# Moving softmax-denominator sums of a masked attention kernel from TensorE to adding DMAs and VectorE

### Which function is being tuned?

```python
Wh = item_embs @ W;  We = entity_embs @ W            # [8192, 64] each
scores = (Wh @ a1)[:, None] + (We @ a2)[None, :]
e = where(scores > 0, scores, 0.2 * scores)
e = where(adj > 0, e, -9e15)
attention = softmax(e, axis=1)
h = elu(attention @ entity_embs + item_embs)
x = layernorm(x + h)
```

### What does the change do?

Seven constants differ. In the fifth segment the pairs 3 to 6 (tiles 33 to 40) are summed by adding DMAs in place of pair 1 (tiles 29 and 30), into the same two sums, with two late pairs of buffers. In the last segment VectorE sums the pairs 5, 6, 8 and 9 (tiles 52 to 55 and 58 to 61, seven additions) in place of 5 and 9 (three additions). ScalarE's share of first passes in the last segment falls from 0.42 to 0.3, which gives 7 tiles in place of 10 to ScalarE and 16 in place of 13 to VectorE. The joins of the numerators begin at tile 48 in place of 55, so that the last two of them come at tiles 61 and 62 and no longer behind the loop; the exponential of the scales moves ahead with them. TensorE sums the fifth segment's two sums at tile 55 in place of 49.

```diff
-ON_ACT = [0.57, 0.92, 0.9, 0.7, 0.68, 0.42]
+ON_ACT = [0.57, 0.92, 0.9, 0.7, 0.68, 0.3]
-JOIN_AT = 13
+JOIN_AT = 6
-ADDED_PAIRS = [[], [], [], [], [1], [0, 1, 2, 3, 4, 7]]
+ADDED_PAIRS = [[], [], [], [], [3, 4, 5, 6], [0, 1, 2, 3, 4, 7]]
 ACCUMULATORS = [0, 0, 0, 0, 2, 3]
-LATE_PAIRS = [0, 0, 0, 0, 0, 4]
-SUMMED_PAIRS = [[], [], [], [], [], [5, 9]]
+LATE_PAIRS = [0, 0, 0, 0, 2, 4]
+SUMMED_PAIRS = [[], [], [], [], [], [5, 6, 8, 9]]
-SUMS_UP_AT = 7
+SUMS_UP_AT = 13
```

### What did one profiled run look like?

One profiled execution on the slowest core, in us unless ns is written; L12 is line 12 of the kernel. 1 busy time (PEld: TensorE's weight loads), 2 busy tenths in 40 slices (PEclk: granted clock), 3 DMA queues, 4 the chain that ended last, 5 costly groups with the idle time before them and its releaser, 6 DMA issues.

```text
span 187.3 us, 3439 instructions; the slowest of 8 cores (184.9 to 187.3 us)
## 1 busy us (share of the span) xinstructions
PE 145.8 (78%) x1053; PEld 42.2 (23%) x1053; DVE 136.7 (73%) x266; ACT 133.6 (71%) x138; POOL 38.4 (21%) x62
## 2 busy tenths in 40 slices
PE   1404352699879977997998989989999999999800
PEld 0103201212312232222321222232223222223300
DVE  3398666675598979996899698942526449899493
ACT  3001562686899779997889979899998998883240
POOL 7996000200000000000000020000188952600000
PEclk9999999999999999999999999999999999999985
DMA  3999999999999999999999997001079999940001
GB/s 39 222 185 167 191 264 179 171 174 172 172 171 182 178 184 156 172 176 169 174 171 180 151 147 255 10 5 10 0 297 197 193 198 203 185 82 3 0 2 56
DMA packets 7020, 27.37 MB, mean 146 GB/s; under 512 B 1026, under 2 KB 1114, under 8 KB 5978
## 3 DMA queue, kind: packets, MB, share of 16 engines
q0 software_dynamic: 6048, 24.38, 72.2%
q1 hardware_dynamic: 810, 2.76, 5.7%
q10 hardware_dynamic: 144, 0.00, 0.0%
HBM read 36.49 MB, written 0.26 MB: 196 GB/s over the span
## 4 chain that ended last, share of the span: by engine, by line
PE 46%; DVE 23%; issue 13%; DMA 12%; ACT 2%; DVEq 1%; another core or an unknown queue 1%; POOL 1%; ACTq 0%; POOLq 0%
PE acc L667 21%; DMA mask<-adj 12%; PE z L640 12%; DVE largest L905 7%; PE acc_den L682 6%; DVE mask L889 4%; PE z L610 2%; PE z L652 2%; DVE t_raw L837 2%; DVE largest L833 2%; DVE probs L947 2%; PE acc_den L699 2%; DVE largest L913 1%; DVE t_max L925 1%
## 5 line engine op out<-in xcount | busy, mean ns | idle before, releaser
L474 ACT ACTIVATE z<-s_row,t 128x1024 f32<-128x1024 f32 x45 | 50.2, 1115 | 8.5 <-DVE t_max L925 5.7
L667 PE MATMUL acc<-probs,ent_sb 128*32 128x512 f32 x400 | 51.3, 618 | 0.0
L481 ACT ACTIVATE probs<-z,t 128x1024 f32<-128x1024 f32 x38 | 41.3, 1104 | 5.6 <-PE z L652 4.1
L640 PE MATMUL z<-mask,score_weights 128*128 128x512 bf16 x130 | 37.8, 397 | 4.7 <-ACT z L474 4.2
L889 DVE TENSOR_SCALAR mask<-mask,w_col 128x1024 bf16<-128x1024 bf16 x65 | 28.7, 488 | 6.7 <-DMA mask<-adj 6.5
L905 DVE TENSOR_TENSOR largest<-largest,mask 128x2048 bf16<-128x2048 bf16 (+1 forms) x23 | 26.5, 1152 | 0.6 <-DVE mask L889 0.3
L682 PE MATMUL acc_den<-probs,pick 128*6 128x512 f32 x168 | 22.7, 596 | 0.0
L947 DVE SCALAR_TENSOR_TENSOR probs<-s_row,t_neg,z 128x1024 f32<-128x1024 f32 x12 | 15.3, 1278 | 7.2 <-PE z L640 7.2
L640 PEld LDWEIGHTS z<-mask,score_weights 128*128 128x128 bf16 x130 | 9.4, 99 | 37.7 <-issue 33.9
L947 DVE SCALAR_TENSOR_TENSOR mask<-s_row,t_neg,z 128x1024 f32<-128x1024 f32 x8 | 10.1, 1279 | 9.6 <-PE z L640 9.5
L484 ACT ACTIVATE probs<-probs,t_col 128x1024 f32<-128x1024 f32 x12 | 13.7, 1144 | 4.3 <-DVE probs L947 4.2
(11 more groups left out here) (117 smaller groups left out, 131.9 us busy)
## 6 DMA issues: line engine op xcount, KB each, us to landing
mask<-adj POOLq DMA_DIRECT2D x9, 512.0 KB, 45.1
mask<-adj POOLq DMA_DIRECT2D x4, 1024.0 KB, 59.4
mask<-mask POOLq DMA_DIRECT2D x8, 512.0 KB, 5.4
mask<-adj POOLq DMA_DIRECT2D x3, 1280.0 KB, 66.1
mask<-probs POOLq DMA_DIRECT2D x6, 512.0 KB, 7.5
mask<-adj POOLq DMA_DIRECT2D x10, 256.0 KB, 59.0
mask<-adj POOLq DMA_DIRECT2D x2, 768.0 KB, 57.3
ent_sb<-ent SPq DMA_DIRECT2D x1, 1216.0 KB, 11.8
```

Of the source, the lines that this page charges most:

```text
L474: nc.scalar.activation(scores(u % Z_SLOTS), s8_row[:], ACT.Relu, bias=t_8[:, k:k + 1]).then_inc(relu_made, 1)
L481: ins = nc.scalar.activation(probs_of(k), scores(slot), ACT.Exp, bias=t_2[:, k:k + 1])
L640: mm = pe.matmul(z[:, slot, half], score_weights[:], mask[:, k, half_cols(half)], start=not BY_ACT[k], stop=True, skip_group_check=True)
L667: mm = pe.matmul(acc[half * F + at:half * F + at + F // 2, :], ent_sb[:, k, at:at + F // 2], probs_of(k)[:, half_cols(half)], start=(k == ...
```

### How long did it take before?

| | |
|---|---|
| time, median of 3 runs | 188.0 us (187.84 to 188.13) |
| the profiled execution's own time | 188.88 us |
| its span on the slowest core | 187.3 us (cores: 184.9 to 187.3) |
| granted TensorE clock, mean by core | 0.975 to 0.984 |
| TensorE matmul busy | 145.8 us (78%), 1053 instructions |
| VectorE busy | 136.7 us (73%), 266 |
| ScalarE busy | 133.6 us (71%), 138 |
| GpSimd busy | 38.4 us (21%), 62 |
| adding and copying DMAs of `probs` tiles | 14 of 512 KB each, 5.4 and 7.5 us to landing (medians) |

### What happened to the run time?

The kernel now needs 6.9% more time.

The changed kernel takes 201.14 us (median of 5 runs, 200.55 to 201.46) against 188.13 us for the kernel before, measured beside it (187.84 to 188.34). The ratio is 1.0687, with a 95% interval of 1.0664 to 1.0709: 13 us slower. The forecast of 189.0 us had the direction right and missed the size by a factor of more than ten; the time lies far outside its range. The change is in six constants, as the diff shows, and not in seven.

What follows compares the result with a forecast made beforehand. TensorE sets the early pace, with ScalarE capping the gain, then VectorE limits from tile 56: 152.8 + 18.5 gives 171.3 us, the last sum 172.5, TensorE's end 174.2, net +1.1 us. Forecast 189.0 us, range 186.9 to 191.0.

Steps and rivals of the forecast that it cites:

- The extra adding DMAs were charged with nothing: Fifth segment: the added DMAs fall into an idle stretch of the DMA engines, so they cost 0 us.
- an early gain of 2.2 us: Ahead of tile 56: about 1.8 of 2.6 us saved on TensorE, plus 0.4 for loads no longer sharing with early adds.
- The last segment's VectorE load: From tile 56's scores to tile 64's first pass: VectorE needs 18.5 us, against some 13 TensorE took between their scores.
- the sum: VectorE from tile 56: first passes 8.4, sums 6.8, joins 1.2, entity sum 0.4, no-edge joins 1.7; then TensorE's end.
- forecast for 152.8: Tile 56's scores, finished at about 155.0 us before the change, come at about 152.8.
- the pressure on VectorE as the limit of the last segment: Behind tile 56 VectorE becomes the limit; the last first pass ends at 171.3 us, where it ended at 169.8.
- the order of the end: VectorE's last sum ends at 172.5 us, then TensorE takes 0.4 for it, 0.86 for a pair, 0.43 for tile 64: 174.2.
- the forecast of +1.1 us: Net on the kernel's end: TensorE's work ends at 174.2 us, where it ended at 173.1.
- a later delay: Last segment: VectorE's last first pass and last sum end 1.5 us later, partly absorbed by slack in TensorE's own work.

### Why was the prediction wrong?

The main cause of the 13 us has two parts, which add up. The adding DMAs in the fifth segment made the copy of the guard row late, so that TensorE waited for it and most cores then ran at half the clock: with the fifth segment's part of the change alone the kernel was 4.7 us slower. And VectorE, with earlier joins, more first passes and more sums, had more to do in the last segment than it could do in time: with that segment's part alone the kernel was 8.4 us slower.

**The extra adding DMAs were charged with nothing, and cost 4.7 us.** The prediction took them to fall into an idle stretch of the DMA engines, and counted on an early gain of 2.2 us. The stretch was there (a DMA share of 0.09 between 120 and 130 us), but something else used the queues in it. Two copies of 22 KB, one for each half of the items, write the guard row into the last segment's tiles. Before the change the second was issued at 127.5 us, the DMA engines were idle, and TensorE scored tile 43 at 131.8 without a wait. With the adding DMAs the engines were about 90% busy, and the second copy, issued at 126.7, landed 6.1 us later. On the slowest core TensorE stood idle for 2.7 us. Its granted clock fell to 0.50 during this wait and stayed there for 6.8 us, which is the 1.2 GHz level in place of 2.4: a group of sixteen matmuls took 3.57 us and not 1.85. It reached the scores after tile 43 at 139.1 us, where before it stood there at 136.0, although 2.6 us of ones-row matmuls had been taken away. The counter-test: with everything else of the change in place, but TensorE adding the guard row itself for the first five tiles, so that the copy has more time, 4.6 us came back.

How much of this is the clock can be read from the cores. All eight waited for 2.7 to 3.1 us. The one that kept its full clock took 3.0 us from tile 43's scores to the next ones, the slowest took 6.0, and their spans were 196.4 and 199.0 us. So the slowest core lost about 3 us to the clock at this place, beside the 2.7 of the wait. A wait of this length does not always bring the clock down, and the slowest core is one on which it did.

The Trainium skill says on its page "DMA: Bandwidth & Descriptors", under "Issuing engines are not separate DMA queues", that transfers started by different engines run on the same 16 DMA engines and interleave. This trace agrees: the row copy went by SyncE's queue and the adding DMAs by GpSimd's, and the small one still took 6.1 us.

**The last segment's VectorE load was the right mechanism, begun eight tiles too late in the sum, and cost 8.4 us.** The prediction counted VectorE's work only from tile 56 on, 18.5 us for what measured 20.3, and held that everything ahead of tile 56 would come 2.2 us earlier. But the joins (VectorE's scalings and additions of the earlier segments' numerators) now begin at tile 48, and with nine first passes among the fourteen tiles ahead of 56 VectorE is full from about 149 us. In the changed kernel tile 56's first pass began at 161.7 us; its scores were forecast for 152.8. By estimate, some 5.3 us of this gap of 8.9 came from the row and the clock (139.1 against a forecast of 133.8 behind tile 43, which is the 136.0 of before less 2.2), and the rest of 3.6 arose between tiles 44 and 56. The division by runs: with the early joins alone the kernel was 0.7 us slower, with three more first passes on VectorE as well 4.9, with four more sums as well 8.4. Each step looks cheap against VectorE's idle time in the kernel before (2.4 of 10 us between 150 and 160). Together they exceed it, and an operation of VectorE in this stage holds up the first pass behind it, then the exponential, then the matmuls that wait for it: TensorE fell from 10.0 to 8.5 of 10 us. The first passes and the sums were only tried on top of what stands ahead of them in this list, so their shares hold in this order.

**Durations were taken as fixed, though VectorE's depend on GpSimd.** The prediction used 0.60 us for a join and 1.14 for a sum (0.68 and 1.22 less an overlap of 0.08). In the changed kernel the joins' five scalings averaged 1.21 us in place of 0.68 and the six additions within a sum 1.52 in place of 1.22, because they now run while GpSimd adds entity tiles. With eleven of these twelve additions left out the durations were 0.68 and 1.22 again, and the kernel was 2.6 us faster. Stretches of the same kind stand in the trace of the kernel with the last segment's part alone (scalings of 1.07 us, two additions of 2.14), so this is mostly a part of the 8.4 us and not a third cause; its price was measured only with the whole change.

The page "SBUF — State Buffer" of the Trainium skill has the rule, under "Who interferes with whom": a VectorE instruction with two SBUF inputs contends with a GpSimd instruction that reads SBUF, while one with at most one SBUF input, outside VectorE's 2-port modes, does not. The trace agrees on both: the first passes, whose second tensor input lies in PSUM, kept their 1.27 us beside a GpSimd addition. On who wins, the same page of the Trainium skill says under "SBUF: two separate sides" that whichever of the two starts first gets the shared ports for the whole instruction. The starts in the records do not always show which one that was. In the changed kernel VectorE's addition is recorded from 168.19 us and GpSimd's from 168.33, and VectorE's is the one that is held, until 1.09 us after GpSimd's end; in the kernel before a scaling recorded from 160.79, with GpSimd's addition from 160.96, kept its 0.68 us. The recorded times of GpSimd are rough, so a lead of 0.14 us in them settles neither who held the ports nor whether the rule failed here.

**What held:** the pressure on VectorE as the limit of the last segment, and the order of the end. After VectorE's last sum (183.1 us) TensorE's last ones-row matmuls ended at 185.2, 2.1 us later against 1.7 in the sum. The early gain was real up to the place of the wait: TensorE came to tile 42's own row 1.5 us earlier than before (129.05 against 130.56 us, medians of the cores), and lost this and more on the next tile. The direction held too, but partly by luck: the forecast of +1.1 us was a small difference between an early gain and a later delay, and where the gain stood the runs show a loss of 4.7 us. What stays open is how the first passes' cost of about 4.1 us divides into VectorE's own time and the longer path from scores to exponential, and why one core kept its clock through the same wait.

### What carries over to other kernels?

An idle stretch of the DMA engines is free only if no small transfer with a near deadline is issued in it: list all DMAs of the stretch, with what waits for them, before filling it, and price a TensorE wait also with the slower clock that can come with it. Where work is moved to an engine that stands in a chain within each tile, add up its load tile by tile over the whole stage, with everything that the same change moves there. And before VectorE gets operations with two inputs in SBUF, look for GpSimd work over the same stretch.

### What did the runs show of the hardware?

- A row copy of 22 KB, by SyncE's queue, needed 6.1 us to land while adding DMAs kept the 16 DMA engines about 90% busy. In the kernel before, with idle DMA engines, nobody waited for it 4.3 us after its issue.
- All eight cores of the changed kernel had an idle stretch of 2.7 to 3.1 us on TensorE. On the slowest the granted clock read 0.50 for 6.8 us, beginning inside the stretch; on core 0, with 3.14 us idle, it stayed at 1.00. In the run with TensorE adding the rows itself, a wait of 0.5 us there left the clock at 1.00.
- VectorE's additions of two 128x1024 tensors in SBUF took up to 2.40 us in place of 1.22 beside a GpSimd addition, and ended 1.09 us after it. First passes with one of their tensors in PSUM kept 1.27 us.
